# One product of every second unit on GpSimd, the first group's rows read one unit later, routing tables laid out by expert

## What was changed

- In odd units the product of the odd values with the turned keys (`odd_a`) moves from VectorE to GpSimd. ScalarE makes a second scaled copy of the odd values for it (`v_odd[:, 1, 1]`), `odd_a` gets two buffers, and GpSimd makes the product one unit ahead, between `odd_products` and the DMA of the unit.
- `read_heads` of group 0, and the layer norm steps behind it, run one unit later. The buffers now need room in nine experts' weights instead of eight, so one expert's weights are loaded after the attention and not during it. For the last group the correction matmuls (`project_fix`) are issued ahead of its last four projections.
- The tables of routing are stored by expert and then tile. The choices are made in parts by `choose`: first choice of tiles 0 to 23 before the last `read_heads`, second choice of them and both of tiles 24 to 27 after the last rows of `h2` are made, and tiles 28 to 31 when their logits are there.
- The one-hot of positions is made by two operations over four tiles instead of eight over one.
- The last `rstd` of GpSimd stands behind three `iota`.

```diff
-        LATE = 8
+        LATE = 9
-                for s in range(8):
-                    wait(pe, pos_done, i * 8 + s + 1)
+                for s in range(8):
+                    if s % 4 == 0:
+                        wait(pe, pos_done, i * 2 + s // 4 + 1)
...
+                wait(act, odd_a_done, (u - 1) // 2 if u % 2 else 0)
+                if u % 2:
+                    act.activation(v_odd[:, 1, 1, :], ps[:, V + 1, HW:WIN], ACT.Copy, scale=gcol[:, cb, 1:2])
+                act.activation(v_odd[:, 0, u % 2, :], ps[:, V + u % 2, HW:WIN], ACT.Copy,
                                scale=gcol[:, cb, 0:1]).then_inc(vcopy_done, 1)
...
-                if cb == 3 and g:
+                if cb == (4 if g == 1 else 3) and g:
                     read_heads(g - 1)
...
-                v.scalar_tensor_tensor(odd_a, half(V + s, 1), gcol[:, cb, 1:2], trig[:, s, :, 0:HW],
-                                       ALU.mult, ALU.mult).then_inc(dassoc_done, 1)
+                if u % 2 == 0:
+                    last = v.scalar_tensor_tensor(odd_a[:, s, :, :], half(V + s, 1), gcol[:, cb, 1:2], trig[:, s, :, 0:HW],
+                                                  ALU.mult, ALU.mult)
+                last.then_inc(dassoc_done, 1)
...
+            def odd_assoc_products(u):
+                s = u % 2
+                pool.wait_ge(vcopy_done, u + 1)
+                pool.wait_ge(trig_done, u + 1)
+                wait(pool, sassoc_done, u - 1)
+                gp.tensor_tensor(odd_a[:, s, :, :], v_odd[:, 1, s, :].unsqueeze(1).to_broadcast([P, 2, HW]), trig[:, s, :, 0:HW],
+                                 ALU.mult).then_inc(odd_a_done, 1)
...
                     odd_products(u + 1)
+                    if u % 2 == 0:
+                        odd_assoc_products(u + 1)
...
+            def choose(k, n0, n1):
+                src = (logits_e, lmask)[k][:, :, n0:n1]
+                eq, one_hot = eqt[:, k, :, n0:n1], ohe[:, k, :, n0:n1]
+                step_(v.tensor_reduce(m1[:, k, n0:n1], of_tile(src), AX.X, ALU.max))
+                step_(v.tensor_tensor(eq, src, over_e(m1[:, k, n0:n1]), ALU.is_equal))
+                step_(v.tensor_tensor(eq, eq, e16.unsqueeze(2).to_broadcast([P, E, n1 - n0]), ALU.mult))
+                step_(v.tensor_reduce(first[:, n0:n1], of_tile(eq), AX.X, ALU.max))
+                step_(v.tensor_tensor(one_hot, eq, over_e(first[:, n0:n1]), ALU.is_equal))
+                if k == 0:
+                    step_(v.scalar_tensor_tensor(lmask[:, :, n0:n1], one_hot, NEG, src, ALU.mult, ALU.add))
...
+            dve.wait_ge(rt_iota, 2)
+            dve.wait_ge(lg_copied, NG - 2)
+            choose(0, 0, NT - 2 * Q)
             read_heads(NG - 1)
...
+            choose(1, 0, NT - 2 * Q)
+            dve.wait_ge(lg_copied, NG - 1)
+            choose(0, NT - 2 * Q, NT - Q)
+            choose(1, NT - 2 * Q, NT - Q)
             dve.wait_ge(rt_iota, 5)
             dve.wait_ge(lg_copied, NG)
             dve.wait_ge(wo_done, NU)
+            choose(0, NT - Q, NT)
+            choose(1, NT - Q, NT)
...
-                    v.tensor_scalar(pos_hot[:, c, s, :], iota_b, posf[:, k, ds(i * 4 + n, 1)], None,
-                                    ALU.is_equal).then_inc(pos_done, 1)
+                for k in range(2):
+                    v.tensor_tensor(pos_hot[:, c, 4 * k:4 * k + 4, :], iota_b.unsqueeze(1).to_broadcast([P, 4, P]),
+                                    posf[:, k, ds(i * 4, 4)].unsqueeze(2).to_broadcast([P, 4, P]), ALU.is_equal).then_inc(pos_done, 1)
```

More of the change, by code:

```diff
@@ L80, in adaln_block @@
         egu_v = egu[:, :].rearrange("p (e k n) -> p e k n", e=E, k=KT)
-        LATE = 8
+        LATE = 9
         late = egu[:, (E - LATE) * KT * 2 * EH:]
         hT = late[:, 0:2 * KT * WIN].rearrange("p (s k t) -> p s k t", s=2, k=KT)
-        odd_a = late[:, 4 * WIN:5 * WIN].rearrange("p (r i) -> p r i", r=2)
+        odd_a = late[:, 16 * WIN:18 * WIN].rearrange("p (s r i) -> p s r i", s=2, r=2)
         odd_p = late[:, 12 * WIN:14 * WIN].rearrange("p (s r i) -> p s r i", s=2, r=2)
-        v_odd = late[:, 5 * WIN:6 * WIN].rearrange("p (s i) -> p s i", s=2)
+        v_odd = late[:, 4 * WIN:6 * WIN].rearrange("p (k s i) -> p k s i", k=2, s=2)
         sums_p = late[:, 6 * WIN:8 * WIN].rearrange("p (s r i) -> p s r i", s=2, r=2)
@@ L89, in adaln_block @@
         xn2 = late[:, 14 * WIN:16 * WIN].rearrange("p (q d) -> p q d", q=Q)
-        assert 16 * WIN <= LATE * KT * 2 * EH
-        EARLY = 8
+        assert 18 * WIN <= LATE * KT * 2 * EH
+        EARLY = 7
         TW = WIN + 1
         early = egu[:, 0:EARLY * KT * 2 * EH]
-        assert EARLY == E - LATE == 8 and KT * 6 * D + 7 * TW <= EARLY * KT * 2 * EH
+        assert EARLY == E - LATE == 7 and KT * 6 * D + 7 * TW <= EARLY * KT * 2 * EH
         wmod = early[:, 0:KT * 6 * D].rearrange("p (k n) -> p k n", k=KT)
@@ L165, in adaln_block @@
         tcol = sb("t_col", [P, TB])
-        logits = sb("logits", [P, NT, E])
+        logits_e = sb("logits", [P, E, NT])
+        logits = logits_e[:, :, :].rearrange("p e n -> p n e")
         NE = NT * E
         vf = v_flat
-        eqt = vf[:, 0:2 * NE].rearrange("p (k n e) -> p k n e", k=2, n=NT)
-        lmask = vf[:, 2 * NE:3 * NE].rearrange("p (n e) -> p n e", n=NT)
+        eqt = vf[:, 0:2 * NE].rearrange("p (k e n) -> p k e n", k=2, n=NT)
+        lmask = vf[:, 2 * NE:3 * NE].rearrange("p (e n) -> p e n", n=NT)
         oh_flat = sb("choices", [P, 2 + 2 * NE], bf16)
         ohe = oh_flat[:, 2:2 + 2 * NE].rearrange("p (k e n) -> p k e n", k=2, e=E)
-        oh = ohe.rearrange("p k e n -> p k n e")
         cum = t_t[:, :].bitcast(bf16).rearrange("p (k e n) -> p k e n", k=2, e=E)
         segm = xa[:, :, :].rearrange("p q d -> p (q d)")
-        expo = r_t[:, :].rearrange("p (n e) -> p n e", n=NT)
+        expo = r_t[:, :].rearrange("p (e n) -> p e n", n=NT)
         iota_p = a_t[:, 0:P]
@@ L423, in _ @@
                         sp.wait_ge(tab_done, CB)
-                    for e in range(2 * g - 2, 2 * g):
+                    for e in range(2 * g - 2, min(2 * g, E - LATE)):
                         for half, src in enumerate((egate_d, eup_d)):
@@ L506, in modulation_rows, with project_fix @@
                 last.then_inc(modr_mm, 1)
+            def project_fix(g):
+                for q in range(Q // 2):
+                    for k in range(KT):
+                        nc.tensor.matmul(ps[:, WO, q * D:(q + 1) * D], hT[:, g % 2, k, HW + q * P:HW + (q + 1) * P],
+                                         fix[:, k, :], start=False, stop=False, skip_group_check=True)
             def project_out(u):
@@ L520, in project_out @@
                         pe.wait_ge(fix_done, KT)
[L521 to L524, removed]
+                    if g < NG - 1:
+                        project_fix(g)
                 for q in range(Q):
@@ L637, in _ @@
                     project_out(u - LAG)
+            project_fix(NG - 1)
             project_out(NU - 4)
@@ L862, in trigs @@
                 wait(act, fassoc_done, u - 1)
+                wait(act, odd_a_done, u // 2 if u % 2 else 0)
                 if cb == 3 and g + 1 < NG:
@@ L984, in _ @@
                     ln_apply(xa, xa, rs1, sh1, rstd1_done, 2 * (g + 2), xn_done)
-                if cb == 3 and g:
+                if cb == (4 if g == 1 else 3) and g:
                     sums_of_x2(g - 1)
-                if cb == 4 and g:
+                if cb == (5 if g == 1 else 4) and g:
                     squares_of_x2(g - 1)
-                if cb == 5 and g:
+                if cb == (6 if g == 1 else 5) and g:
                     ln_apply(xn2, xr, rs2, sh2, rstd2_done, 2 * g, h2n_done)
@@ L1140, in assoc_products @@
                 wait(dve, fassoc_done, u)
-                v.scalar_tensor_tensor(pair(EA), half(V + s, 0), gcol[:, cb, 1:2], trig[:, s, :, HW:2 * HW], ALU.mult, ALU.mult)
-                v.scalar_tensor_tensor(odd_a, half(V + s, 1), gcol[:, cb, 1:2], trig[:, s, :, 0:HW],
-                                       ALU.mult, ALU.mult).then_inc(dassoc_done, 1)
+                last = v.scalar_tensor_tensor(pair(EA), half(V + s, 0), gcol[:, cb, 1:2], trig[:, s, :, HW:2 * HW], ALU.mult, ALU.mult)
+                if u % 2 == 0:
+                    last = v.scalar_tensor_tensor(odd_a[:, s, :, :], half(V + s, 1), gcol[:, cb, 1:2], trig[:, s, :, 0:HW],
+                                                  ALU.mult, ALU.mult)
+                last.then_inc(dassoc_done, 1)
             def position_sums(u):
@@ L1162, in assoc_sums @@
                 g, b, w, cb = unit(u)
+                s = u % 2
                 wait(dve, dassoc_done, u + 1)
+                if u % 2:
+                    dve.wait_ge(odd_a_done, u // 2 + 1)
                 for r in range(2):
-                    last = v.tensor_tensor_scan(pair(EA)[:, r, :], pair(EA)[:, r, :], odd_a[:, r, :],
+                    last = v.tensor_tensor_scan(pair(EA)[:, r, :], pair(EA)[:, r, :], odd_a[:, s, r, :],
```

(40 more changed lines are left out.)

7 lines of the change are left out of this document (3 added, 4 removed).

## What the kernel has to compute

```python
def attn(x):                                   # per batch row, per head
    k = exp(1j * (x @ Wk) * 10);  v = x @ Wv
    rotors = exp(1j * t * freqs)
    pos   = real(cumsum(v * rotors) * conj(rotors)) / sqrt(t)
    assoc = real(cumsum(v * conj(shift(k))) * k) / sqrt(t)
    return (pos * gate[:, 0] + assoc * gate[:, 1]) @ Wo

def ffn(x):
    w, idx = top_k(softmax(x @ router_w), 2)   # two choices per token
    rank = number of earlier tokens with the same choice
    keep = rank < capacity                      # a slot per kept choice
    return scatter_add(w * (silu(xe @ gate_w) * (xe @ up_w)) @ down_w)

x = x + ga * attn(layernorm(x) * (1 + ca) + sa)
x = x + gb * ffn(layernorm(x) * (1 + cb) + sb)
```

## Baseline

| | before |
|---|---|
| time, median of 3 runs | 873.82 us (872.15 to 875.9) |
| profiled execution: time, span | 877.31 us, 875.6 us |
| busy share PE, DVE, ACT, POOL | 80%, 70%, 53%, 68% |
| attention, units (turns of unit 0 and 63 begin at) | 24.5 us, 481.8 us |
| POOL in a unit: L1491, L1483, L1499, L1505, mean of one | 2181, 1200, 882, 1523 ns |
| last unit's heads to the first gather of rows | 492.9 us to 571.6 us |
| experts' blocks | from 573 us to about 825 us |

### Its profile

One profiled execution on the slowest core, in us unless ns is written; L12 is line 12 of the kernel. 1 busy time (PEld: TensorE's weight loads), 2 busy tenths in 40 slices (PEclk: granted clock), 3 DMA queues, 4 the chain that ended last, 5 costly groups with the idle time before them and its releaser, 6 DMA issues.

```text
span 875.6 us, 11894 instructions
## 1 busy us (share of the span) xinstructions
PE 703.7 (80%) x2529; PEld 424.1 (48%) x2531; DVE 614.6 (70%) x1080; ACT 463.7 (53%) x1277; POOL 596.7 (68%) x668
## 2 busy tenths in 40 slices
PE   3998898989989799898998730469999999999700
PEld 2344464555545456454564630335666656556400
DVE  2599969998999989999999779932222222222368
ACT  3796656778767778668855211613333333333342
POOL 6677749878878789787887511347777777777700
PEclk9999999999989999999999955569999999999955
DMA  4534335748448475564654579022222222222297
GB/s 144 193 73 96 73 72 114 178 100 238 94 100 230 103 197 117 120 172 94 160 105 97 144 234 348 19 85 85 84 84 84 84 86 88 78 84 85 67 328 253
DMA packets 67615, 113.56 MB, mean 130 GB/s; under 512 B 8880, under 2 KB 46768, under 8 KB 67568
## 3 DMA queue, kind: packets, MB, share of 16 engines
q0 software_dynamic: 16656, 53.75, 27.4%
q1 hardware_dynamic: 48800, 59.27, 19.9%
q10 hardware_dynamic: 2112, 0.01, 0.1%
HBM read 48.66 MB, written 31.33 MB: 91 GB/s over the span
## 4 chain that ended last, share of the span: by engine, by line
PE 41%; DVE 21%; POOL 14%; issue 10%; DMA 9%; ACT 3%; DVEq 1%; SPq 0%; POOLq 0%; ACTq 0%
PE ps L711 16%; PE ps L727 8%; POOL position_heads L1491 6%; DMA position_heads<-egu 6%; PE ps L599 4%; PE ps L608 3%; DVE egu L1156 3%; PE ps L526 3%; POOL egu L1483 3%; POOL head_parts L1505 2%; PE ps L703 2%; PE ps L719 2%; DVE egu L1142 2%; DVE ps L1165 2%; DVE trig L1365 2%
## 5 line engine op out<-in xcount | busy, mean ns | idle before, releaser
L1491 POOL TENSOR_TENSOR position_heads<-egu,rotor_tables 128x1024 f32<-128x1024 f32 x64 | 139.6, 2181 | 59.7 <-DVE egu L1156 56.7
L599 PE MATMUL ps<-egu,attention_weights 128*128 128x512 f32 x256 | 139.1, 670 | 43.5 <-DVE turns L1116 41.8
L711 PE MATMUL ps<-egu,xgT 128*128 x316 | 152.2, 604 | 2.9 <-issue 1.2
L1412 DVE TENSOR_TENSOR head_parts<-head_parts,ps 128x256 f32<-128x256 f32 x79 | 33.3, 421 | 146.5 <-ACT head_parts L1011 146.5
L526 PE MATMUL ps<-attention_weights,head_parts 128*128 128x256 f32 x512 | 125.0, 389 | 4.9 <-POOL head_parts L1505 4.9
L608 PE MATMUL ps<-egu,attention_weights 128*128 128x512 f32 x256 | 126.7, 619 | 0.0
L1011 ACT ACTIVATE head_parts<-ps 128x256 f32<-128x256 f32 x79 | 30.3, 384 | 142.7 <-PE ps L711 142.7
L1505 POOL TENSOR_TENSOR head_parts<-position_heads 128x512 f32<-128x512 f32 x63 | 95.9, 1523 | 14.3 <-DMA position_heads<-egu 14.2
L526 PEld LDWEIGHTS ps<-attention_weights,head_parts 128*128 128x128 f32 x512 | 95.4, 194 | 17.9 <-POOL head_parts L1505 5.3
L1599 POOL DMA_INDIRECT y_scratch<-xr_and_h,row_indices x79 | 79.7, 1009 | 25.4 <-issue 20.6
L599 PEld LDWEIGHTS ps<-egu,attention_weights 128*128 128x128 f32 x256 | 49.6, 205 | 95.4 <-DVE turns L1116 54.4
(11 more groups left out here) (209 smaller groups left out, 1339.0 us busy)
## 6 DMA issues: line engine op xcount, KB each, us to landing
position_heads<-egu POOLq DMA_DIRECT2D x63, 512.0 KB, 4.9
y_scratch<-xgT SPq DMA_DIRECT2D x8, 1024.0 KB, 8.1
egu<-y_scratch SPq DMA_DIRECT2D x16, 512.0 KB, 8.3
xa<-in_L_attn_x_dram SPq DMA_DIRECT2D x8, 512.0 KB, 4.0
xr_and_h<-in_L_attn_x_dram SPq DMA_DIRECT2D x8, 512.0 KB, 4.9
x_scratch<-xr_and_h SPq DMA_DIRECT2D x8, 512.0 KB, 3.4
egu<-in_L_ffn_gate_w_dram SPq DMA_DIRECT2D x16, 256.0 KB, 6.2
egu<-in_L_ffn_up_w_dram SPq DMA_DIRECT2D x16, 256.0 KB, 6.4
```

Source lines behind the costliest of these rows:

```text
L599: last = nc.tensor.matmul(ps[:, U, :], wk[:, k, cb * P:(cb + 1) * P], hT[:, g % 2, k, :], start=(k == 0), stop=(k == KT - 1))
L711: last = nc.tensor.matmul(ps[:, 2 + (s - 1) % 2, :], xgT[:, k, (s - 1) % 4, :], egu_v[:, ds(e, 1), k, :], start=(k == 0), stop=(k == KT - 1))
L1491: gp.tensor_tensor(heads_p[:, s, :, :].rearrange("p r (par i) -> p r par i", par=2), sums_p[:, s, :, :].unsqueeze(2).to_broadcast([P, 2, 2 ...
```

## Expected

VectorE was taken to set the pace in the attention and, by its routing chain, the end behind it. Savings of 12 + 6 + 9 + 7 = 34 us gave 840 us, range 828 to 856.

## Timing with the edit

Change in run time: -1.3%.

The changed kernel takes 864.01 us (median of 10 runs, 861.1 to 869.65) against 875.55 us for the kernel before in the same comparison (median of 10): ratio 0.9873, 95% interval 0.9851 to 0.9896. It is faster by 1.3%, 11 us, where 34 us were forecast.

What follows compares the result with a forecast made beforehand.

Steps and rivals of the forecast that it cites:

- The product on GpSimd: In the attention: moving the odd units' product from VectorE to GpSimd was to save 12 us.
- I count 12 of the 21 us: In the attention, 32 odd units free 21 us of VectorE; hand-over waits between two nearly full engines leave 12 us.
- The first group: In the attention: VectorE's longest projection wait, 7.8 us, should mostly go with rows read one unit later, saving 6 us.
- The choices: Between last logits and scan, 11.7 us: three quarters of the work goes into idle 3.87 and 6.05 us, saving 9 us.
- The map: In the routing map: two one-hot operations for eight cut a chunk from 3.08 to about 2.2 us, saving 7 us.
- The extra late weights: After the attention: 0.5 MB of weights loaded late should land before the map is done; no cost counted.
- The other side: In the attention: GpSimd, 38 us more loaded, sets the pace, losing 20 us or more; near 880 us, slower chance 0.02.

## Afterwards

### Why the prediction was wrong

The direction was right and the size was not: 11 us of 34. The main cause of the measured 11 us is the choices of experts, made in time in which VectorE had been idle: from the last heads to the scan of choices 33.1 us became 24.9 us, 8.2 us saved, and the same 24.9 us stand in all nine kernels that have this part of the change. The later reading of the first group adds 2.5 us and the new one-hots 0.4 us. The product on GpSimd adds little: with it back on VectorE the kernel took 867.2 us (ratio 0.9917, where the changed kernel has 0.9873), 3.9 us by the ratios and by estimate between 1 and 7. In the traces it gains 2.6 us in units 2 to 11, loses 1.0 us in the two units with the first group's rows and 1.2 to 2.2 us in the last unit, and gains nothing in units 14 to 63.

**The product on GpSimd: 12 us forecast, about 4 found by the times and about 0 by the traces. This is the step that failed most.** The loads came out near the forecast: in 100 us of attention VectorE works 93.4 us (92 forecast) and GpSimd 92.3 us (92.5 forecast). The failed step is the one from loads to time, "I count 12 of the 21 us": a guess with no row behind it. ScalarE's second copy was not in the sum, and it takes ScalarE from 75.0 to 78.7 us. The runs put it into a table, as ratios to the kernel before:

| odd product of odd units | with ScalarE's second copy | without it |
|---|---|---|
| made by GpSimd | 0.9873 (0.9851 to 0.9896) | 0.988 (0.9837 to 0.9924) |
| made by nobody | 0.9875 (0.9835 to 0.9916) | 0.9738 (0.9694 to 0.9781) |
| made by VectorE | | 0.9917 (0.9892 to 0.9941) |

With no price paid at all, VectorE's 21 us less work were worth 1.8% (0.9917 to 0.9738), 15.7 us, by the intervals give or take some 4. Either price alone takes more than three quarters of that back (0.0137 and 0.0142 of 0.0179), and both together take no more. So this is not one new bottleneck: each price is enough by itself. That is what two chains close behind VectorE's would give, one through GpSimd's in-order queue and the DMA that adds, one from TensorE's values through ScalarE's copies. The waits fit this reading, but no run measured how far behind these chains stood before. When GpSimd has the product, VectorE waits 10 to 12 us for GpSimd's other product (0.8 us before); when it has not, but the copy is there, VectorE waits 10.4 us for ScalarE's copies (3.1 us before, and 5.9 us with neither product nor copy). My own first reading of the two traces, that GpSimd's queue was the one cause, fell with the run in which nobody made the product and the time stayed at 863.4 us. Whether the copy costs by its place in ScalarE's queue or by its time stays open: with the second copy behind the first the kernel took 868.3 us, but GpSimd's product was in it and its price alone hides what the place is worth.

The rows suggest why a share of work of 92% leaves no room. GpSimd's unit is not free to slide: the heads of a unit cannot start before VectorE's sums, the sum of heads not before the DMA has landed (4.6 us after its issue in the median, 9.4 us in one unit in which three other transfers were issued within 1.1 us of it), and the next odd product stands behind both. Odd units shortened (the one with the group's rows from 10.23 to 9.40 us on average), and even units gave it back (the first of a group from 6.34 to 7.15 us).

**The first group: 6 us forecast, 2.5 us found.** The 7.8 us wait for the projection did disappear, but it was the sign of a late TensorE, not a wait of its own. With the reading one unit later VectorE ran into the next thing that TensorE had not made, the turns of unit 13, and stood 4.7 us there. With the reading put back the wait was 8.8 us and the two units took 23.98 us for 21.15 us; TensorE's granted clock, 0.93 and 1.00 in them, is not the cause, as two kernels with the later reading took 21.2 and 21.5 us at 0.92. The step that failed: a wait was taken off in full because the operation behind it moved, without asking when its releaser's next product comes.

**The choices: 9 us forecast, 8.2 us found.** The idle 3.87 and 6.05 us held the work, with 0.1 us over in the first. The work itself grew from 11.7 to 13.5 us, because it is now made in six parts, so 9.9 us of idle time filled gave 8.2 us. No run undid this part alone, but the whole stretch is one chain of VectorE, and the other parts of the change do not show in it. The reductions over strided data were slower (0.81 us for 384 elements, where 512 contiguous ones took 0.69 us), and the one-hot of choices, once stored contiguously, took 0.56 us for 384 elements where it had taken 2.38 us for 512. The ranks and slots came out even, as assumed: 14.74 us from scan to map in both, products 1.86 to 1.22 us, reductions 1.21 to 1.86 us.

**The map: 7 us forecast, 0.4 us found. This is the second large miss.** The price of the new one-hots was right (1.28 us for two), the price of the old ones was not: of the 2.37 us for eight, 1.0 us was VectorE standing still while GpSimd made its distances; in the last chunk, with no distances beside them, the same eight took 1.38 us. The change took the victim away, not the conflict, and the standing still moved to the next operation (0.48 to 1.52 us). With GpSimd's distances made twice a chunk grew from 3.05 to 4.09 us; with none on GpSimd the operations were back at 0.49 us, though the map as a whole stayed at 26.04 us, as VectorE then made the distances itself. The Trainium skill, page "SBUF — State Buffer", section "SBUF: two separate sides", says that a VectorE operation with two SBUF inputs and a GpSimd operation that reads SBUF exclude each other for the whole instruction; these traces agree, 1.04 us for each of GpSimd's operations.

**The extra late weights,** loaded after the attention and not during it, cost nothing that shows: the first gather waits for the map's rows, which VectorE finished at 556.4 us, and starts right behind them.

The other side, a kernel near 880 us because GpSimd sets the pace, did not happen. Half of its mechanism did: VectorE waits for GpSimd's products, but only by about as much as it had saved.

### What to carry to other kernels

When an engine at 96% is relieved, first ask how near the others' chains are: leave the moved work out altogether in one run, and each price in another, before counting any of it. Busy shares add up right and still say nothing about queues that hand over to each other in every unit. And an operation that is longer beside another engine's work than alone carries that wait inside its length: compare it with an instance that runs alone before pricing its replacement.

### What the runs showed of the hardware

- A VectorE operation kept out by GpSimd shows no idle time; its own length grows: 0.48 to 1.52 us for 316 elements, and a cast of 64 elements from 0.20 to 1.12 us beside GpSimd's first distances. GpSimd's operations grow in the same way, from 1.25 to 1.69 us behind VectorE's one-hots.
- The same conflict did not show in the attention, where VectorE's products read one input from PSUM: their mean was 753, 750 and 743 ns before and 753, 749 and 741 ns with 27 more GpSimd products beside them.
- Writing bf16 with a stride of 32 elements took 2.38 us for 512 elements; contiguously, 0.56 us for 384.
